# Opening loads of an adaptive linear layer and an int8 FFN: contiguous DRAM blocks in place of half rows

### What does this kernel compute?

```python
out = jnp.einsum('btc,oc->bto', x, W_base) + b_base
h = jnp.einsum('btc,erc->bter', x, As)
lora = jnp.einsum('bter,eor,be->bto', h, Bs, w)
y = out + lora * SCALING
...
lhs_scale = _absmax_scale(lhs, (2,))     # lhs is y
rhs_scale = _absmax_scale(rhs, (0,))
q_lhs = jnp.clip(jnp.round(lhs / lhs_scale), -127., 127.).astype(jnp.int8)
q_rhs = jnp.clip(jnp.round(rhs / rhs_scale), -127., 127.).astype(jnp.int8)
acc = jax.lax.dot_general(q_lhs, q_rhs, (((2,), (0,)), ((), ())), preferred_element_type=jnp.int32)
return x + acc.astype(jnp.float32) * lhs_scale * rhs_scale
```

### What was edited?

Three loads, each issued in two halves, read their halves from DRAM as one contiguous block of 512 KB each. Before, a half was 4 KB out of each of 128 rows that are 8 KB long. The arrays are laid out so on the host; the first batch's tokens get a tensor of their own (x_t_first), beside x_t, from which the other batches are read as before. What lands in SBUF is the same, in the same order.

```diff
             def load_first_tiles(h):
-                src = x_t[0].rearrange("p (t k c) -> p t k c", t=NT, k=KC)
-                sp.dma_start(xt[:, 0, 2 * h:2 * h + 2], src[:, 2 * h:2 * h + 2]).then_inc(xt_first_in[h], 16)
+                sp.dma_start(xt[:, 0, 2 * h:2 * h + 2], x_t_first[h].rearrange("p (t k c) -> p t k c", t=2, k=KC)
+                             ).then_inc(xt_first_in[h], 16)
 
             sp.dma_start(lora_sb[:], lora).then_inc(lora_in, 16)
-            w_rows = w_base_t.rearrange("(p k) o -> p k o", k=KC)
             for h in range(2):
-                sp.dma_start(w_base[:, 2 * h:2 * h + 2], w_rows[:, 2 * h:2 * h + 2]).then_inc(w_in[h], 16)
+                sp.dma_start(w_base[:, 2 * h:2 * h + 2], w_base_t[h].rearrange("p (k o) -> p k o", k=2)).then_inc(w_in[h], 16)
                 if h == 0:
                     load_first_tiles(0)
             sp.dma_start(bias_all[:], bias.unsqueeze(0).to_broadcast([P, O])).then_inc(bias_in, 16)
             load_first_tiles(1)
-            f_rows = ffn_w.rearrange("p (n k) -> p n k", n=NB)
             for h in range(2):
-                sp.dma_start(f_raw[:, 2 * h:2 * h + 2], f_rows[:, 2 * h:2 * h + 2]).then_inc(f_in[h], 16)
+                sp.dma_start(f_raw[:, 2 * h:2 * h + 2], ffn_w[h].rearrange("p (n k) -> p n k", n=2)).then_inc(f_in[h], 16)
...
+        "x_t_first_dram": x_t[0].reshape(p, 2, -1).transpose(1, 0, 2),
...
-        "w_base_t_dram": np.asarray(L0_cond_W_base).T,
+        "w_base_t_dram": np.asarray(L0_cond_W_base).T.reshape(p, 2, -1).transpose(1, 0, 2),
...
-        "ffn_w_dram": np.asarray(L0_ffn_rhs).T.reshape(-1, p, o).transpose(1, 0, 2).reshape(p, -1),
+        "ffn_w_dram": np.asarray(L0_ffn_rhs).T.reshape(2, -1, p, o).transpose(0, 2, 1, 3).reshape(2, p, -1),
```

More of the change, by code:

```diff
@@ L5, with adaln_ffn_kernel @@
 P = 128
-def adaln_ffn_kernel(nc, x, x_t, lora, w_base_t, bias, ffn_w, out):
+def adaln_ffn_kernel(nc, x, x_t, x_t_first, lora, w_base_t, bias, ffn_w, out):
     fp32, f32r, bf16 = mybir.dt.float32, mybir.dt.float32r, mybir.dt.bfloat16
@@ L20, in adaln_ffn_kernel @@
     ER = lora.shape[0]
-    O = w_base_t.shape[1]
+    O = bias.shape[0]
     N = out.shape[2]
@@ L722 @@
         "x_in_dram": x,
-        "x_t_dram": x.reshape(b, p, tok // p, p, c // p).transpose(0, 3, 2, 4, 1).reshape(b, p, tok * c // p),
+        "x_t_dram": (x_t := x.reshape(b, p, tok // p, p, c // p).transpose(0, 3, 2, 4, 1).reshape(b, p, tok * c // p)),
+        "x_t_first_dram": x_t[0].reshape(p, 2, -1).transpose(1, 0, 2),
         "lora_dram": np.concatenate([
```

### What did one profiled run look like?

One profiled execution on the slowest core, in us unless ns is written; L12 is line 12 of the kernel. 1 busy time (PEld: TensorE's weight loads), 2 busy tenths in 40 slices (PEclk: granted clock), 3 DMA queues, 4 the chain that ended last, 5 costly groups with the idle time before them and its releaser, 6 DMA issues.

```text
span 293.0 us, 4581 instructions
## 1 busy us (share of the span) xinstructions
PE 282.8 (97%) x1256; PEld 206.1 (70%) x1256; DVE 246.0 (84%) x477; ACT 161.1 (55%) x280; POOL 181.1 (62%) x149
## 2 busy tenths in 40 slices
PE   5998999999999999999999999999999999999992
PEld 2685777777777777777777777777777777777761
DVE  3698799888898887989889888888889989888675
ACT  3658665645655564665556466455546645644331
POOL 1644457586666658566666856656685765666453
PEclk9999999999999999999999999999999999999998
DMA  7993253865849587595948867494865949445594
GB/s 209 418 424 97 45 171 107 281 206 187 228 152 290 157 279 205 180 240 153 312 127 258 220 197 239 123 318 150 267 194 195 254 119 320 154 115 188 138 290 185
DMA packets 44393, 61.47 MB, mean 210 GB/s; under 512 B 34912, under 2 KB 35168, under 8 KB 40416
## 3 DMA queue, kind: packets, MB, share of 16 engines
q1 hardware_dynamic: 44384, 61.36, 68.0%
HBM read 36.45 MB, written 16.78 MB: 182 GB/s over the span
## 4 chain that ended last, share of the span: by engine, by line
PE 94%; DMA 2%; DVE 1%; issue 1%; ACT 0%; SPq 0%; DVEq 0%
PE y_ps L256 20%; PE y_ps L257 20%; PE y_ps L258 20%; PE z_ps L301 18%; PE w_ps L238 5%; PE w_ps L239 5%; PE w_ps L240 5%; DMA w_base<-w_base_t_dram 2%; PE w_ps L376 1%; PE w_ps L327 0%; DVE z_last L633 0%; PE y_ps L317 0%; PE z_ps L312 0%; DVE w_lo L527 0%; DVE w_ps L523 0%
## 5 line engine op out<-in xcount | busy, mean ns | idle before, releaser
L662 POOL TENSOR_TENSOR xt_lo<-xt,xt_hi 128x512 fp32r<-128x512 f32 x64 | 82.7, 1293 | 94.6 <-ACT xt_hi L416 86.7
L256 PE MATMUL y_ps<-w_hi,xt_hi 128*128 128x512 f32 x256 | 100.5, 393 | 1.8 <-issue 1.4
L421 ACT ACTIVATE q<-y_ps,y_inv 128x512 f32<-128x512 f32 x64 | 44.1, 690 | 105.0 <-DVE y_inv L541 105.0
L257 PE MATMUL y_ps<-w_lo,xt_hi 128*128 128x512 f32 x256 | 99.7, 390 | 0.0
L258 PE MATMUL y_ps<-w_hi,xt_lo 128*128 128x512 f32 x256 | 99.6, 389 | 0.0
L671 POOL TENSOR_TENSOR out_sb<-z,x_res 128x512 f32<-128x512 f32 x62 | 80.2, 1295 | 8.4 <-DVE z L548 8.4
L533 DVE TENSOR_TENSOR y_ps<-y_ps,bias_all 128x512 f32<-128x512 f32 x64 | 44.5, 695 | 19.0 <-PE y_ps L258 19.0
L301 PE MATMUL z_ps<-f_q,q_t 128*128 128x512 bf16 x244 | 58.0, 380 | 0.0
L256 PEld LDWEIGHTS y_ps<-w_hi,xt_hi 128*128 128x128 f32 x256 | 48.1, 188 | 14.0 <-issue 3.4
L257 PEld LDWEIGHTS y_ps<-w_lo,xt_hi 128*128 128x128 f32 x256 | 48.2, 188 | 10.2
L258 PEld LDWEIGHTS y_ps<-w_hi,xt_lo 128*128 128x128 f32 x256 | 48.1, 188 | 10.2
(11 more groups left out here) (64 smaller groups left out, 138.8 us busy)
## 6 DMA issues: line engine op xcount, KB each, us to landing
x_res<-x_in_dram SPq DMA_DIRECT2D x16, 1024.0 KB, 6.6
xt<-x_t_dram SPq DMA_DIRECT2D x15, 1024.0 KB, 5.2
out_dram<-out_sb SPq DMA_DIRECT2D x30, 512.0 KB, 3.2
w_base<-w_base_t_dram SPq DMA_DIRECT2D x2, 512.0 KB, 6.4
xt<-x_t_dram SPq DMA_DIRECT2D x2, 512.0 KB, 7.7
f_raw<-ffn_w_dram SPq DMA_DIRECT2D x2, 512.0 KB, 9.7
q_t<-q_int SPq DMA_TRANSPOSE x62, 2.6
out_dram<-out_sb SPq DMA_DIRECT2D x3, 256.0 KB, 2.0
```

The costliest lines, as they stand in the source:

```text
L256: nc.tensor.matmul(ps[:], hi, w_hi[:, s, k], start=(k == 0), stop=False)
L257: nc.tensor.matmul(ps[:], hi, w_lo[:, s, k], start=False, stop=False)
L421: nc.scalar.activation(q[:, t % 2], y_ps[t][:], ACT.Copy, bias=MAGIC + Q_OFF, scale=y_inv[:, n:n + 1]).then_inc(q_set, 1)
L662: nc.gpsimd.tensor_tensor(xt_lo[:, s, t], xt[:, s, t], xt_hi[:, s, t].bitcast(fp32), ALU.subtract).then_inc(xt_lo_set, 1)
```

### How long did it take before?

| | before |
|---|---|
| median of 3 runs | 295.06 us (294.87 to 295.9) |
| profiled execution | 294.75 us, span 293.0 us |
| TensorE busy | 282.8 us (97%) |
| VectorE busy | 246.0 us (84%) |
| GpSimd busy | 181.1 us (62%) |
| ScalarE busy | 161.1 us (55%) |
| granted TensorE clock | 0.997 |

### Faster or slower?

Run time stayed within half a per cent, down by 0.43%.

| | before | after |
|---|---|---|
| median | 296.01 us (294.36 to 297.24, 22 runs) | 294.21 us (293.57 to 296.51, 22 runs) |
| profiled execution | 294.75 us, span 293.0 us | 293.57 us, span 291.8 us |
| executions above 295.5 us | 14 of 22, their median 296.12 us | 5 of 22, their median 296.26 us |
| the others | 8 of 22, their median 294.91 us | 17 of 22, their median 293.78 us |

The ratio of the means (294.48 to 295.75 us) is 0.9957, 95% interval 0.9937 to 0.9977: faster by 0.43%, about 1.3 us; the medians lie 1.80 us apart, since that of before falls among its longer executions. The last two rows matter: with either kernel no execution falls between 295.1 and 295.8 us, or 294.6 and 295.8 us. The executions come in a lower and an upper group, and the three runs of before, known ahead of the prediction, had two in the lower one.

What follows compares the result with a forecast made beforehand. TensorE, busy 97% of the span, was taken to start its real work behind the first half of w_base. From 295.06 us, about 0.4 us won on that load gave 294.6 us, range 293.3 to 295.6 us.

Steps and rivals of the forecast that it cites:

- What bounds the kernel there: Opening up to 12 us: waits run through the first half of w_base; landing it earlier moves the end nearly equally.
- as long as the first tokens keep pace: Opening: the first tokens' cast waited 3.33 us for their transfer, started at 8.57 us, and the first product needed it.
- bias and f_raw are not waited for: Opening loads: f_raw lands at about 13 to 14 us and bias earlier; neither stands in the chain of waits.
- half rows alone do not make a transfer slow, and I expect the slow stretch to remain for the most part: Opening loads: later half rows moved at 355 to 444 GB/s, so contiguous blocks would win perhaps 0.4 us.
- the slow stretch: From 4.2 to 7.2 us, transfers at only 82 to 273 GB/s with first halves of w_base and tokens in flight.
- 0.4 us won: First half of w_base: estimated gain out of the 5.12 us from its issue to its landing.
- the other case: Row distance causes the slow stretch: w_base lands at 5.4 in place of 6.4 us, 1.0 us won, 294.1 us.

### Why was the prediction right in direction and too small in size?

**What bounds the kernel there: right, but a second arrival was as near.** The prediction said that the first half of w_base stands in the chain of waits and that the end moves by what it is won, as long as the first tokens keep pace. In the profiles w_base landed 1.11 us earlier (4.01 us after its issue, before 5.12), the products from which TensorE runs almost without a gap started 1.18 us earlier (10.56 us, before 11.74), and the span was 1.2 us shorter; in a second pair of profiles w_base landed 1.0 us and the products started 0.86 us earlier. The end does follow this start: in ten of the eleven profiled executions, of all variants, the time is the start of the products plus 282.97 to 283.06 us (in the other one plus 283.59 us).

But the tokens had no time to spare, which the prediction did not work out. A fit over the profiles: the products start 5.3 us after the first half of w_base lands or 3.2 us after the first tokens land, whichever is later, to within 0.05 us (two profiles in which folds ran at TensorE's lower clock, and the products started later, are left aside). In the kernel before both arrivals give the same start: w_base landed at 6.38 us, the tokens at 8.55 us, so 11.7 us either way, and 11.74 us was measured. So by this fit an earlier w_base alone could win next to nothing, and the tokens had to come earlier too. That bias and f_raw are not waited for in the chain of before was right.

**The step that failed: "half rows alone do not make a transfer slow, and I expect the slow stretch to remain for the most part", 0.4 us won.** It was read from later half rows of the same trace, which moved at 355 to 444 GB/s. The runs show the contrary for the first tokens. With w_base alone put back to half rows the kernel kept the whole gain (ratio to before 0.9954, 0.9935 to 0.9972). With the tokens alone put back it lost more than half of it (0.9982, 0.9957 to 1.0007), and the transfers were slow again, 164 to 287 GB/s from 4.8 to 7.5 us. With the tokens as half rows in a tensor of their own, two sets of runs gave 0.9976 (0.9945 to 1.0008) and 1.0007 (0.9975 to 1.0039). So the tokens' half rows are the cause. They are read right behind the first half of w_base, and they go with a late w_base where both are half rows: in the seven profiles with at most one of the two in half rows w_base landed 4.0 to 4.4 us after its issue, in the four with both 4.8 to 5.2 us. The term of the sum that was too small is thus the 0.4 us won on w_base: 1.0 to 1.1 us were measured. The prediction's price for the other case, 1.0 us won, was close to the 1.13 us by which the shorter executions moved (294.91 to 293.78 us).

The Trainium skill ("DMA: Bandwidth & Descriptors", section "Latency and other measured facts") lists HBM row pitches at large powers of two as a cause of falling rates (207 GB/s at 512 KiB, 103 GB/s at 4 MiB), and contiguous tiles or padded rows as the cure. The runs here agree with the cure, at a pitch of only 8 KB: the contiguous blocks took the shorter executions from 294.91 to 293.78 us. No run here shows that the pitch is the reason, as half rows 8 KB apart moved at 355 to 444 GB/s later in the same trace.

**What the prediction had no term for: when TensorE's clock rises.** Executions of both kernels come in a lower and an upper group, parted at 295.5 us, whose medians lie 1.2 us (before) and 2.5 us (after) apart. In the one profiled execution of the upper group, with the tokens as half rows of x_t, the fold matmuls took 0.43 us each (1.2 GHz) until past 10 us, in the profiles of the lower group 0.23 us (2.4 GHz). Its products started at 13.10 us and it took 296.09 us, 283.0 us more, so all of its delay lies in the opening. In the profile of before, TensorE had finished its warm-up matmuls at 4.9 us and sat idle for 1.6 us until w_base came; with the change that wait is 0.6 us. With 13 warm-up matmuls in place of 8 and the loads nearly as late as before, the upper group was empty (0 of 10 executions, against 11 of 19), and the median fell from 296.18 to 294.8 us. With the change 5 of 22 executions are in the upper group, before 14 of 22 (and 33 of 62 in the further executions of before that were measured beside the experiments).

The Trainium skill ("TensorE: Matmul & The Clock Gate", Part 1) says that the number of matmuls at the lower clock differs from run to run of one kernel. The profiles here agree: in two of the kernel with the tokens as half rows of a tensor of their own, the first two matmuls on w_base took 1.33 and 1.10 us.

**The main cause of the measured 1.3 us, in numbers.** It is the contiguous blocks of the first tokens. As half rows of x_t the tokens landed at 8.26 to 9.27 us (five profiles), as contiguous blocks at 6.84 to 7.90 us (four); with the whole change w_base came 1.0 to 1.1 us earlier too, and the lower group moved from 294.91 to 293.78 us. The upper group did not move (296.12 and 296.26 us), but fewer executions fell into it. The means of the groups' medians, weighted with their counts, are (8 x 294.91 + 14 x 296.12) / 22 = 295.68 us before and (17 x 293.78 + 5 x 296.26) / 22 = 294.34 us after. How the 1.34 us divide depends on the order of counting: the changed kernel's groups at the old share of 14 of 22 would give 295.36 us, the old groups at the new share of 5 of 22 would give 295.19 us. So 0.3 to 0.8 us are the earlier chain, and 1.0 to 0.5 us that fewer executions run the opening at the lower clock.

**What was luck.** The forecast time, 294.6 us, lies near the 294.21 us measured, but it was counted from 295.06 us, the median of three executions; over 22 executions the kernel before had a median of 296.01 us. The gain was about 1.3 us by the means, some three times the 0.4 us that the prediction worked with.

**What stays open.** Why the tokens' half rows are slow and the later ones are not. How the half rows cost time in a tensor of their own: the lower groups there were 294.92 and 294.93 us, but the tokens landed at 7.06 and 7.98 us in the two profiles, little or no later than contiguous ones. Whether f_raw's layout has a part, as it was not put back alone. And what sets the share of the upper group: with the tokens as half rows many executions were in it (4 of 10 inside x_t, 9 of 18 in a tensor of their own) although w_base landed early in their profiles and TensorE waited for it only 0.4 to 0.8 us. The one profile of the upper group had an idle time of 0.71 us, the lower-group profile of before 1.61 us, so the length of the idle time alone does not decide it, and the warm-up run closed the gap and lengthened the warm-up at once. That the upper group is the late clock rests on one profile and on the warm-up run.

### What carries over to other kernels?

Where the first loads set the start, lay each of them out as one contiguous block, and look behind the tensor that the chain of waits names: here the transfer queued behind it arrived just as late for its own use, and its layout was the cause. Where times of one kernel come in groups, look at the matmul durations of the opening, and try keeping TensorE at work until its first operand lands; five more warm-up matmuls took 1.4 us off the median of the kernel before, the layout 1.8 us. A later transfer that moves fast is weak evidence that the same pattern is fast at the start.

### What was not expected of the hardware?

- While 128 partitions read one 2 KB row of DRAM, the transfers moved at 102 to 171 GB/s in the changed kernel; with 128 copies of the row, contiguous, they moved at 376 to 437 GB/s in the same stretch of the one profile taken. In the kernel before, the same read showed no such dip: with the tokens late, the transfers moved at 355 to 444 GB/s when the bias came.
- The slow stretch at the start was not the same in every execution, with either layout: the tokens in half rows of a tensor of their own landed at 7.98 us in one profile, with the kernel at 294.77 us, and at 7.06 us in another, with the kernel at 293.96 us; contiguous tokens landed at 6.84 us in one profile of the changed kernel and at 7.74 us in another.
